# z in four loads, and another order of first maxima and first scores, in the lead-in of an attention and feed-forward kernel

## The edit

The 32 batches of z come in four loads of eight, two on each queue, each with its own semaphore, and the maximum of each quarter is reduced by itself; the reductions of quarters 0 and 2 stand ahead of the last steps of the query scale. The first maxima of batch 0 use the bank pair `psA` in place of `psS2`. The maxima of batch 0 are stored ahead of its stacked-key loads, two of those four loads go to ScalarE's queue, and the loads of x for batches 3 and 4 go behind the query stores of batch 1. The first two `scores` of batch 0 stand ahead of key products 9 to 12, and the later calls of the lead-in are put in another order on TensorE, ScalarE and VectorE.

```diff
+Z_OF = [slice(NB // 4 * n, NB // 4 * (n + 1)) for n in range(4)]
 FIRST_MAXIMA = (0, 2, 1, 3)
...
+        kt_rows = kt_d.rearrange("r n (b k) -> (r n) b k", k=NK).rearrange("(i r) b k -> r i b k", r=HR)
+        def kst_part(b, role):
+            head, first, n, r, c0, c1, k0 = ((0, 0, 6, 0, 0, NK, 0), (1, 0, 5, HR, NK, P, 0),
+                                             (1, 1, 5, 0, 0, REST, CUT), (2, 1, 5, HR, REST, REST + NK, 0))[role]
+            src = kt_rows[:, head:head + 3 * (n - 1) + 1:3, bass.ds(b.index(), 1), k0:k0 + c1 - c0]
+            return kst[r:r + HR, b.par, first:first + 2 * (n - 1) + 1:2, c0:c1], src.rearrange("r i b k -> r i (b k)")
         block = ctx.enter_context(nc.Block())
...
-            kt_rows = kt_d.rearrange("r n (b k) -> (r n) b k", k=NK).rearrange("(i r) b k -> r i b k", r=HR)
-            def load_kst(b):
-                roles = ((0, 0, 6, 0, 0, NK, 0), (1, 0, 5, HR, NK, P, 0),
-                         (1, 1, 5, 0, 0, REST, CUT), (2, 1, 5, HR, REST, REST + NK, 0))
-                for head, first, n, r, c0, c1, k0 in roles:
-                    src = kt_rows[:, head:head + 3 * (n - 1) + 1:3, bass.ds(b.index(), 1), k0:k0 + c1 - c0]
-                    sp.dma_start(kst[r:r + HR, b.par, first:first + 2 * (n - 1) + 1:2, c0:c1],
-                                 src.rearrange("r i b k -> r i (b k)")).then_inc(kst_in[b.par], DMA)
+            def load_kst(b, roles=range(4)):
+                for role in roles:
+                    to, rows_of = kst_part(b, role)
+                    sp.dma_start(to, rows_of).then_inc(kst_in[b.par], DMA)
...
             load_x(b0)
-            sp.dma_start(wk[:, :], wk_d).then_inc(consts_in, DMA)
-            sp.dma_start(z[:, 0:KB, :], z_d[:, 0:KB, :]).then_inc(consts_in, DMA)
-            sp.dma_start(z[:, KB:NB // 2, :], z_d[:, KB:NB // 2, :]).then_inc(z_rest[0], DMA)
+            sp.dma_start(wk[:, :], wk_d).then_inc(wk_in, DMA)
+            for n in range(2):
+                sp.dma_start(z[:, Z_OF[n], :], z_d[:, Z_OF[n], :]).then_inc(z_in[n], DMA)
             load_x(b1)
...
                 sp.dma_start(zc[:, b, :], zz_d[:, b, :]).then_inc(zc_in[b], DMA)
-            for b in (b0, b1):
-                sp.wait_ge(x_in[b.par], DMA)
-                load_x(b + 2)
-            sp.wait_ge(x_in[0], 2 * DMA)
-            load_x(b0 + 4)
+            sp.wait_ge(x_in[0], DMA)
+            load_x(b0 + 2)
             sp.wait_ge(qh_ready, 1)
...
             stack_q(b0)
+            store_maxima(b0)
             sp.wait_ge(kt_stored, PARTS * DMA)
-            load_kst(b0)
-            store_maxima(b0)
+            load_kst(b0, range(2, 4))
             sp.wait_ge(qh_ready, 2)
...
             store_q(b1, ql, 1)
+            for b in (b1, b0 + 2):
+                sp.wait_ge(x_in[b.par], b.at2(DMA))
+                load_x(b + 2)
...
                 act.dma_start(dst, src).then_inc(query_consts_in, DMA)
-            act.dma_start(z[:, NB // 2:, :], z_d[:, NB // 2:, :]).then_inc(z_rest[1], DMA)
+            for n in range(2, 4):
+                act.dma_start(z[:, Z_OF[n], :], z_d[:, Z_OF[n], :]).then_inc(z_in[n], DMA)
             for dst, src in ((headmask[:, :], headmask_d), (mask[:, :], mask_d), (wv[:, :], wv_d)):
...
             maxima_copied(b0)
+            act.wait_ge(zeroed, 2)
+            act.wait_ge(kst_ready, 2 * DMA)
+            act.wait_ge(kt_stored, PARTS * DMA)
+            for role in range(2):
+                to, rows_of = kst_part(b0, role)
+                act.dma_start(to, rows_of).then_inc(kst_in[0], DMA)
             later_keys(8)
             v_copy(b0, M0)
-            for n in range(9, EARLY):
-                later_keys(n)
             exps(b0, 0)
+            later_keys(9)
+            exps(b0, 1)
+            later_keys(10)
             x_copied(b0 + 2)
-            exps(b0, 1)
+            later_keys(11)
+            later_keys(12)
+            exps(b0, 2)
             q_high(b0 + 2)
+            exps(b0, 3)
             maxima_copied(b1)
+            exps(b0, 4)
             later_keys(EARLY)
-            exps(b0, 2)
-            exps(b0, 3)
+            exps(b0, 5)
             later_keys(EARLY + 1)
-            exps(b0, 4)
-            exps(b0, 5)
             later_keys(EARLY + 2)
...
+            def largest_z(n):
+                dve.wait_ge(z_in[n], DMA)
+                largest(zmax[:, n:n + 1], z[:, Z_OF[n], :].rearrange("p b k -> p (b k)"))
+                step_done()
             def query_bound():
...
                 nc.vector.tensor_tensor(bound_of[:, 0:1], wmax[:, 0:1], wmax[:, 1:2], ALU.add).then_inc(bound_in, 1)
+                dve.wait_ge(wk_in, DMA)
+                largest(wmax[:, 2:3], wk[:, :])
+                step_done()
                 dve.wait_ge(bound_done, 1)
...
                 dve.sem_inc(root_in, 1)
-                dve.wait_ge(consts_in, 2 * DMA)
-                largest(wmax[:, 2:3], wk[:, :])
-                step_done()
+                for n in (0, 2):
+                    largest_z(n)
                 dve.wait_ge(root_done, 1)
...
-                for n in range(2):
-                    dve.wait_ge(z_rest[n], DMA)
-                    largest(zmax[:, n:n + 1], z[:, NB // 2 * n:NB // 2 * (n + 1), :].rearrange("p b k -> p (b k)"))
-                for _ in range(2):
-                    step_done()
-                nc.vector.scalar_tensor_tensor(bound_of[:, 1:2], zmax[:, 0:1], zmax[:, 1:2], wmax[:, 2:3],
+                largest_z(1)
+                nc.vector.scalar_tensor_tensor(zmax[:, 4:5], zmax[:, 0:1], zmax[:, 1:2], zmax[:, 2:3],
+                                               ALU.max, ALU.max).then_inc(scale_step, 1)
+                step_done()
+                largest_z(3)
+                nc.vector.scalar_tensor_tensor(bound_of[:, 1:2], zmax[:, 4:5], zmax[:, 3:4], wmax[:, 2:3],
                                                ALU.max, ALU.mult).then_inc(bound_in, 1)
...
             for j in FIRST_MAXIMA:
-                maximum(b0, j, (psS2, psA)[j // 2], FIRST_MAXIMA)
+                maximum(b0, j, (psA, psS2)[j // 2], FIRST_MAXIMA)
             value_bound()
...
+            low_part(b0, 0)
             maximum(b1, 2)
-            low_part(b0, 0)
-            maximum(b1, 3)
             low_part(b0, 1)
             x_statistics(b2 + 1)
+            x_moments(b2 + 1)
+            maximum(b1, 3)
+            output_weights()
+            low_part(b0, 2)
             q_low(b2)
-            x_moments(b2 + 1)
+            maximum(b2, 0)
+            low_part(b0, 3)
             x_statistics(b2 + 2)
             x_moments(b2 + 2)
-            maximum(b2, 0)
-            low_part(b0, 2)
-            low_part(b0, 3)
-            output_weights()
+            maximum(b2, 1)
+            low_part(b0, 4)
             centre(w1r, F + NE)
+            low_part(b0, 5)
             x_statistics(b2 + 3)
-            maximum(b2, 1)
             x_moments(b2 + 3)
-            low_part(b0, 4)
-            low_part(b0, 5)
...
             x_transposed(b0)
-            pe.wait_ge(consts_in, 2 * DMA)
-            for n in range(2):
+            pe.wait_ge(wk_in, DMA)
+            pe.wait_ge(z_in[0], DMA)
+            for n in range(3):
                 key_products(n)
...
             query_half(b0, 0)
+            bound_sum(1)
             query_half(b0, 1).then_inc(q_done, 1)
-            bound_sum(1)
-            pe.wait_ge(z_rest[0], DMA)
-            for n in range(2, 5):
-                key_products(n)
+            key_products(3)
+            pe.wait_ge(z_in[1], DMA)
+            key_products(4)
+            pe.wait_ge(k_scale, 1)
+            maxima_scores(b0, 0, psA)
             pe.wait_ge(ktl_ready, 2)
-            maxima_scores(b0, 0, psS2)
-            maxima_scores(b0, 2, psA)
+            maxima_scores(b0, 2, psS2)
             key_products(5)
             pe.wait_ge(max_ready, 1)
-            maxima_scores(b0, 1, psS2)
+            maxima_scores(b0, 1, psA)
             key_products(6)
             pe.wait_ge(max_ready, 2)
-            maxima_scores(b0, 3, psA)
+            maxima_scores(b0, 3, psS2)
             key_products(7)
...
             maxima_transposed(b0)
-            pe.wait_ge(z_rest[1], DMA)
+            pe.wait_ge(z_in[2], DMA)
             key_products(8)
...
             values_projected(b0, M0)
+            b2 = Batch(0, 2)
+            scores(b0, 0)
+            scores(b0, 1)
             key_products(9)
...
             maxima_scores(b1, 1)
+            pe.wait_ge(ql_ready, 2)
+            x_transposed(b2)
+            key_products(11)
             pe.wait_ge(v_copied, 1)
-            for n in range(11, EARLY):
-                key_products(n)
-            scores(b0, 0)
-            scores(b0, 1)
-            b2 = Batch(0, 2)
+            pe.wait_ge(z_in[3], DMA)
+            key_products(12)
             pe.wait_ge(max_ready, 6)
             maxima_scores(b1, 2)
-            pe.wait_ge(ql_ready, 2)
-            x_transposed(b2)
+            scores(b0, 2)
```

(25 more changed lines are left out.)

## The computation

```python
x = x + xattn(layernorm(x), ctx_512, Wq, Wkv, Wo)
x = x + ffn(layernorm(x), Ws1, Ws2, W1, W2, Wr)

def xattn(x, z, Wq, Wkv, Wo):
    Q = (x @ Wq.T).reshape(B, xN, 16, 16)
    KV = (z @ Wkv.T).reshape(B, zN, 2, 16, 16)
    K, V = KV[:, :, 0], KV[:, :, 1]
    attn = softmax(einsum('bqhd,bkhd->bhqk', Q, K) * SCALE, axis=-1)
    return einsum('bhqk,bkhd->bqhd', attn, V).reshape(B, xN, 256) @ Wo.T

def ffn(x, Ws1, Ws2, W1, W2, Wr):
    out_shared = square(relu(x @ Ws1)) @ Ws2
    ...
    return out_shared + out_routed
```

## Where the time went without the edit

| | |
|---|---|
| time, median of 3 | 416.47 us (414.74 to 417.38) |
| the profiled execution's own time | 417.13 us |
| its span | 415.3 us |
| busy: TensorE, VectorE, ScalarE, GpSimd | 95%, 90%, 79%, 63% |
| granted TensorE clock, mean | 0.99 |
| chain that ended last, by engine | PE 69%, POOL 8%, DVE 7%, DMA 6%, issue 4% |

### Its profile

One profiled execution on the slowest core, in us unless ns is written; L12 is line 12 of the kernel. 1 busy time (PEld: TensorE's weight loads), 2 busy tenths in 40 slices (PEclk: granted clock), 3 DMA queues, 4 the chain that ended last, 5 costly groups with the idle time before them and its releaser, 6 DMA issues.

```text
span 415.3 us, 12317 instructions
## 1 busy us (share of the span) xinstructions
PE 392.9 (95%) x4242; PEld 334.5 (81%) x4242; DVE 375.4 (90%) x889; ACT 326.5 (79%) x669; POOL 261.0 (63%) x397
## 2 busy tenths in 40 slices
PE   8897899999869999999999999999999999998894
PEld 4566798888768888888878888888888888887682
DVE  6969999999868999999999999999999999998577
ACT  2568888888767888888878888888888888888741
POOL 5686788888861777666665667686666665552211
PEclk9999999999998999999999999999999999999899
DMA  8787768887785778979698698888888677653011
GB/s 266 225 183 174 173 152 206 211 212 176 147 218 136 176 191 200 208 173 209 161 203 198 153 192 209 189 203 209 180 201 200 167 174 179 160 140 89 28 36 51
DMA packets 141438, 72.23 MB, mean 174 GB/s; under 512 B 43680, under 2 KB 137984, under 8 KB 141376
## 3 DMA queue, kind: packets, MB, share of 16 engines
q1 hardware_dynamic: 140080, 69.76, 70.3%
q10 hardware_dynamic: 1296, 1.68, 1.2%
HBM read 43.69 MB, written 24.83 MB: 165 GB/s over the span
## 4 chain that ended last, share of the span: by engine, by line
PE 69%; POOL 8%; DVE 7%; DMA 6%; issue 4%; SPq 3%; ACT 2%; POOLq 0%; DVEq 0%; ACTq 0%
PE M L1322 16%; PE M L1334 11%; PE psO L1281 10%; PE psS L1262 8%; PE psA L1293 6%; PE M L1370 5%; PE M L1313 5%; DMA qst<-mh 3%; DMA zw<-in_z 2%; PE psA L1306 2%; PE M L1364 1%; PE psA L1307 1%; PE psA L1300 1%; DMA kt_scratch<-ktl 1%; POOL kbd L582 1%
## 5 line engine op out<-in xcount | busy, mean ns | idle before, releaser
L682 ACT ACTIVATE ph<-psS,sscale 128x512 f16<-128x512 f32 x192 | 124.4, 648 | 24.5 <-PE psO L1281 15.3
L996 DVE TENSOR_TENSOR pl<-psS,ph 128x512 f16<-128x512 f32 x192 | 120.9, 641 | 17.9 <-ACT psS L684 14.6
L684 ACT ACTIVATE psS<-psS,sscale 128x512 f32<-128x512 f32 x192 | 118.6, 618 | 0.0
L1005 DVE TENSOR_REDUCE nm<-psA 128x8 f32<-128x616 f32 x126 | 99.3, 788 | 6.9 <-PE psA L1293 6.6
L582 POOL TENSOR_TENSOR kbd<-kth,headmask 128x616 f16<-128x616 f16 x64 | 76.6, 1219 | 2.6 <-ACT kth L669 2.6
L1281 PE MATMUL psO<-vh,ph 128*128 128x34 f16 (+1 forms) x704 | 73.5, 178 | 1.5 <-DVE pl L996 1.5
L1281 PE MATMUL psO<-vh,pl 128*128 128x34 f16 (+1 forms) x704 | 72.6, 177 | 0.0
L1281 PE MATMUL psO<-vl,ph 128*128 128x34 f16 (+1 forms) x704 | 72.6, 177 | 0.0
L1262 PE MATMUL psS<-qst,kst 128*128 128x256 f16 x352 | 64.6, 273 | 6.3 <-DMA qst<-mh 5.3
L1281 PEld LDWEIGHTS psO<-vh,ph 128*128 128x128 f16 x704 | 60.5, 96 | 9.1 <-DVE pl L996 2.4
L1334 PE MATMUL M<-xnT,wq 128*128 128x256 f32 x256 | 61.9, 385 | 0.4 <-ACT wq L741 0.2
(11 more groups left out here) (138 smaller groups left out, 746.7 us busy)
## 6 DMA issues: line engine op xcount, KB each, us to landing
qst<-qt_scratch SPq DMA_DIRECT2D x32, 288.0 KB, 3.8
X<-in_x SPq DMA_DIRECT2D x32, 256.0 KB, 4.5
qt_scratch<-qh SPq DMA_DIRECT2D x64, 128.0 KB, 4.0
out<-ost SPq DMA_DIRECT2D x32, 256.0 KB, 3.6
qst<-qt_scratch SPq DMA_DIRECT2D x32, 240.0 KB, 4.4
xT<-in_xt SPq DMA_DIRECT2D x22, 256.0 KB, 4.5
qt_scratch<-ql SPq DMA_DIRECT2D x32, 128.0 KB, 4.6
zc<-in_zz SPq DMA_DIRECT2D x32, 90.0 KB, 4.0
```

The source lines that it names most:

```text
L682: nc.scalar.activation(ph[:, e, 0:n, :], src, ACT.Exp, scale=sscale[:, 0:1])
L684: nc.scalar.activation(src, src, ACT.Exp, scale=sscale[:, 0:1]).then_inc(ph_ready, 1)
L996: nc.vector.tensor_tensor(pl[:, e, 0:n, :], psS[e][:, 0:n * S].rearrange("p (n q) -> p n q", n=n), ph[:, e, 0:n, :], ALU.subtract).then_in ...
L1005: nc.vector.tensor_reduce(nm[:, t, 8 * h:8 * h + 8].rearrange("p (g h) -> p g h", g=2), src, AX.X, ALU.max, negate=True).then_inc(max_read ...
```

## Forecast, written ahead of the run

TensorE, busy without a gap from 51 us, was taken as the bound, so lead-in savings should reach the end: 0.6 + 0.3 + 1.3 = 2.2 us, 416.5 to 414.3 us, 8 in 10 between 411.8 and 416.8.

## On the chip

Change in run time: +1.6%.

The changed kernel takes 421.26 us (median of 11, 418.79 to 426.62) against 416.05 us before (median of 11, 412.22 to 418.90). The ratio is 1.0165, with a 95% interval of 1.013 to 1.020: it is slower, by 5 to 7 us.

What follows compares the result with a forecast made beforehand.

Steps and rivals of the forecast that it cites:

- early scores as work that is moved, not removed: Lead-in, TensorE: first scores of batch 0 overtake four key products, which are still done; 1.3 us gain counted.
- transfers that leave sooner land sooner: Lead-in, stacked operands: maxima store issued ahead of two key loads leaves about 1.5 us earlier, within the 1.3 us gain.
- exponentials start sooner under the same products: Lead-in, ScalarE: earlier scores let exponentials begin sooner, the reason given for counting 1.3 us.
- The terms for the key scale and the first maxima: Lead-in: quartered z reductions gain 0.6 us of 1.39; first maxima in the other bank gain 0.3 us more.
- the query scale slipped: Lead-in, VectorE: two early reductions ahead of the query scale delay query weights and second bound product; only 0.6 us counted.
- The rival: Lead-in: TensorE waits for stacked operands, late x loads hold statistics and maxima; 2 us each, 418.5 us; no separate chance.

## Afterwards

### Why the prediction was wrong

The forecast was 414.3 us, 2.2 us faster; measured was 421.26 us, 5.2 us slower. The main cause is the new late order of the lead-in, which puts work that must wait ahead of work that is ready, on TensorE and on ScalarE: with the order of before put back from the value product of batch 0 on, and all else left changed, the kernel took 415.49 us against 415.50 us.

**The step that failed: early scores as work that is moved, not removed.** The change puts the first two score groups of batch 0 ahead of four key products, and the prediction counted 1.3 us of gain for that. What they overtook was not only work but the cover of a wait. In the kernel before, TensorE ran key products and first maxima until 25.7 us, with one pause of 0.38 us, and the stacked operands landed at about the same time. In the changed kernel the operands still let the scores start only at 25.64 us, and TensorE stood idle for 3.12 us with ready products in line behind the scores. Moving only the two score groups ahead in the kernel before cost 1.0% (0.6 to 1.4%).

**The term behind it: transfers that leave sooner land sooner.** The maxima store did leave 2.04 us sooner, at 20.17 us, but it took 4.8 us from issue to landing instead of 3.4, and the last stacked-key load, issued near 21.6 us in both kernels, took 4.0 us instead of 2.9 (issues with their size and median us to landing, before first):

```profile
qst<-mh SPq DMA_DIRECT2D x1, 88.0 KB, 3.4
kst<-kt_scratch SPq DMA_DIRECT2D x1, 36.1 KB, 2.9
```

```profile
qst<-mh SPq DMA_DIRECT2D x1, 88.0 KB, 4.8
...
kst<-kt_scratch SPq DMA_DIRECT2D x1, 36.1 KB, 4.0
```

The DMA engines were close to full there (share 0.97 between 20 and 22 us, 0.75 before). The longer flights fit that, but no run tests the load by itself. The last operand landed near 25.6 us in both: the store before (22.21 + 3.4), the key load after (21.6 + 4.0). With the flights of before it would have landed near 24.5 us, an estimate (21.6 + 2.9): this key load now stood behind the store and left no sooner, so even then not all of the 2.04 us would have reached the scores.

**What the sum left out: ScalarE's order.** The prediction let exponentials start sooner under the same products and gave the rest of the new order no price. ScalarE runs what it is given in order: with exponential group 2 ahead of the copy of batch 2's queries it stood idle for 2.31 us until a value product was done; the last query product ended near 33.2 us, and its copy began at 35.01 us. Key copies and the copy of the maxima were held up in the same way, and TensorE then waited for them. With the first two score groups put back and this order left in, the kernel was still 1.64% slower (1.24 to 2.03%); with only ScalarE's copies moved ahead of the exponentials as well, 0.28% (-0.09 to 0.65%). The Trainium skill says of the queues of ScalarE, VectorE and GpSimd that they are strictly first in, first out (PSUM — Partial Sum Buffer, section "Engine vs sequencer instructions"); the trace agrees, with a copy that began 1.8 us after its source was complete, since it stood behind the exponential.

**The clock, which the sum did not have either.** After 3.12 us of standing still TensorE was granted 0.50, 1.2 GHz of 2.4, between 28 and 30 us, and over the lead-in its products took 1.69 us more. Where products of zeros filled that wait, the clock stayed at 1.00 and fell in the next stretch of waits instead, to 0.54 between 36 and 46 us, and the kernel stayed at 1.52% slower. The Trainium skill tells of a kernel in which each wait for a transfer throttles the array, so that the next work starts cold (TensorE: Matmul & The Clock Gate, section "HAM oscillation — how this bites in real kernels"); the fall behind the wait of 3.12 us agrees. The later fall came behind several shorter waits: with only the first two score groups put back none was over 1.8 us. In the changed kernel waits of up to 1.40 us in that place brought no fall (1.00 from 36 to 46 us), and no run shows why.

**How the 6.04 us of the lead-in divide, as an estimate.** The time from the transposed maxima of batch 0 to those of batch 3, the lead-in interval, grew from 33.63 to 39.67 us in the profiled executions, 1.69 us of it busy at half clock and 4.35 us idle. Two ways of counting give two divisions. With ScalarE's copies moved ahead in the changed kernel the interval was 37.18 us: 2.49 us for their order, 3.55 us for the rest, close to the 3.70 us that the early scores alone cost in the kernel before. With only the first two score groups put back instead, the same work came 2.56 us sooner up to the first maxima of batch 2, and lost 2.82 us again to a clock that fell later. Without that fall the interval would be 39.99 - 2.82 = 37.17 us: 2.50 us for the early scores, their fall of the clock included, and 3.54 us for the new order behind them. The parts do not simply add up: the order alone cost as much as both (39.99 us), because the fall of the clock at its own waits came on top.

**The terms for the key scale and the first maxima came out near their size, and paid nothing.** The forecast was 0.6 us sooner for the scale and 0.3 us more for the first maxima. In the profiled executions the scale was ready 0.23 us sooner and the first maxima product started 0.48 us sooner (15.24 against 15.72 us), of which 0.22 us were left when the maxima were transposed. But the profiled execution after began this chain 0.47 us later, as the query weights at the start took longer on TensorE (first step of the query scale on VectorE, before first):

```profile
6.93 0.16 DVE L879 TENSOR_SCALAR bound<-psA 128x1 f32<-128x1 f32 x1 [0.48 <-PE psA L1234]
```

```profile
7.40 0.16 DVE L895 TENSOR_SCALAR bound<-psA 128x1 f32<-128x1 f32 x1 [0.63 <-PE psA L1257]
```

Counted from that step, the scale took 5.82 us instead of 6.52, and the maxima of batch 0 were transposed after 11.70 us instead of 12.39; all seven traces with z in four loads have 11.70 or 11.71 us, and the two with the old loads 12.39 and 12.33. As the prediction feared, the query scale slipped, by 0.62 us from the same step, and held back the query half that the second bound product stands behind. A gain of 0.6 to 0.7 us is too small for the times to show: with only the late order undone the ratio was 1.0003 (0.9975 to 1.0031).

**The rival named the mechanism and was too cheap.** The prediction's way to slower had TensorE waiting for the stacked operands, with 2 us for it and 2 us for late loads of x, together 418.5 us (by its own terms, 414.3 and twice 2, it is 418.3). The first half came true, with 3.12 us of waiting and a fall of the clock that had no price. The second did not: with the loads of x in their new place and only the late order undone, the lead-in interval was 33.63 us, as before. ScalarE's order stood in its place.

### What to carry to other kernels

On an engine that works in order, a call may only move ahead of others if its operands come sooner too; otherwise the ready work behind it loses its place, and the wait that it covered comes to light. Before moving transfers ahead, look at whether the DMA engines have room: here, at a share of 0.97, a store issued 2.04 us sooner took 1.4 us longer to land. On the engine that feeds the busiest one, put short copies that others need ahead of long work that waits for a release.

### What the runs showed of the hardware

The fall of the clock moved from one stretch of waits to another between runs of nearly the same order of work: at 26 to 30 us in the changed kernel, at 36 to 46 us with the first wait filled or taken away. The times of the changed kernel go with its mean granted clock: the executions at 0.973 and 0.974 took 423.98 to 426.62 us, those at 0.981 to 0.985 421.02 to 422.23 us, those at 0.989 to 0.994 418.79 to 420.81 us. The 23 executions of the kernel before that ran beside four of the experiments were at 0.988 to 0.999. The profiled execution of the changed kernel, at 0.994, was its second quickest, so the usual execution lost more to the clock than the trace shows, and where it did is not shown.

The same loss shows at another place of the span. Between the marks of batches 8 and 9 every kernel of this document waits once for the maxima store of a batch. In four profiled executions TensorE waited 0.88 to 2.35 us there, the granted clock was 1.00 over the stretch, and TensorE was busy for 12.84 or 12.85 us. In the five others it waited 2.68 to 3.70 us, the clock fell behind the wait (0.90 or 0.91 over the stretch), and the same products took 14.52 or 14.53 us. So in these traces one wait of 2.68 to 3.70 us cost TensorE some 1.7 us of half clock on top, as the wait of 3.12 us in the lead-in of the changed kernel did (1.69 us).
